# Second layer's attention: float32 probabilities as stationary operand, output normalised per token and then transposed

## The edit

The exponential is written once, in float32, to one of three buffers, and is not split. The value product now has the probabilities as the stationary operand (128 keys x 128 queries) and V with a column of ones as the moving one (33 columns), both plain float32: 16 such matmuls per head in place of 8 fp32r ones of 512 columns. The output has tokens on partitions, with the denominator beside it; VectorE inverts and multiplies for two heads at a time. Four heads' output is then transposed by TensorE, split by ScalarE and VectorE out of PSUM, and used by the output product as before. The round trip of the denominators through DRAM goes. The low parts of the Q and K stacks move from VectorE to GpSimd. V is no longer split. At the end of a sequence the transposes of the next sequence stand behind the third output product in place of between the earlier ones. Counts of semaphores follow.

```diff
+O_TURN = 3
 T_ORDER = [(0, 0), (0, 1), (1, 0), (1, 1), (0, 2)]
 for _h in range(H):
     T_ORDER += [x for x in ((_h + 2, 0), (_h + 2, 1), (_h + 1, 2)) if x[0] < H]
+    if _h % HG == 1 and _h > HG:
+        T_ORDER.append(((_h - HG) // HG, O_TURN))
+T_ORDER.append((KC - 1, O_TURN))
...
-        VS = r(16384, TT, H * 96)
-        VSH = VS.rearrange("p t (h c) -> p t h c", c=96)
...
-        PTH = [r(at, TT, S) for at in (27136, 36864)]
-        PTL = [r(at, TT, S) for at in (29184, 38912)]
-
+        PT = [nc.alloc_sbuf_tensor_at(f"probabilities_T_{i}", [P, TT, S], F32, offset=arena_at + 4 * (16384 + 2048 * i))[:] for i in range(3)]
+        VF = nc.alloc_sbuf_tensor_at("values", [P, TT, H, HD + 1], F32, offset=arena_at + 4 * 27136)[:]
...
-            def denominators(n, h):
-
-
-                g, q = h // HG, h % HG
-                sp.wait_ge(c_ocp, H * n + h + 1)
-                sp.dma_start(den_rows[g % 2, q:q + 1, :], SLD[h % 4][32:33, :]).then_inc(c_den[q], 16)
-                if q == HG - 1:
-                    since(sp, c_deni, KC * n + g - 1)
-                    for s_ in c_den:
-                        sp.wait_ge(s_, 16 * (KC * n + g + 1))
-                    sp.dma_start(DEN[:, g % 2], den_rows[g % 2].rearrange("q (p i) -> p q i", i=S // P)).then_inc(c_dencp, 16)
-                    sp.wait_ge(c_deni, KC * n + g + 1)
-                    sp.dma_start(inv_rows[g % 2].rearrange("q (p i) -> p q i", i=S // P), DENI[:, g % 2]).then_inc(c_denst, 16)
-                    sp.wait_ge(c_denst, 16 * (KC * n + g + 1))
-                    since(sp, c_on, KC * n + g)
-                    for r_ in range(HG):
-                        sp.dma_start(RC[HD * r_:HD * r_ + HD], inv_rows[g % 2, r_].partition_broadcast(HD)).then_inc(c_rcld, 16)
...
+                def stack_low(h):
+
+                    cols = slice(h * HD, (h + 1) * HD)
+                    for x, (src, st, lo) in enumerate(((QF, QS[h % 2], slice(64, 96)), (KF, KS[h % 2], slice(32, 64)))):
+                        pool.wait_ge(c_sth, 2 * (H * n + h) + x + 1)
+                        pool.tensor_tensor(st[:, :, lo], src[:, :, cols], st[:, :, 0:HD].bitcast(F32), ALU.subtract).then_inc(c_stl, 1)
+
                 for h in range(H):
-                    for t in range(TT):
-
-                        if t % 2 == 0:
-                            pool.wait_ge(c_exp, 64 * n + TT * h + t + 1)
-                        else:
-                            pool.wait_ge(c_phd, 32 * n + 2 * h + t // 2 + 1)
-                        pool.tensor_tensor(PTL[h % 2][:, t], PE[t], PTH[h % 2][:, t].bitcast(F32), ALU.subtract).then_inc(c_pl, 1)
-                    if h == H - 2:
-                        nxt = after(phase, n, last)
-                        if nxt:
-                            rstd(seq(*nxt))
+                    stack_low(h)
+                nxt = after(phase, n, last)
...
-                    for x, (src, st, _, lo) in enumerate(halves):
-                        dve.wait_ge(c_stack, 4 * (H * n + h) + x + 1)
-                        dve.tensor_tensor(st[:, :, lo], src[:, :, cols], st[:, :, 0:HD].bitcast(F32), ALU.subtract).then_inc(c_stack, 1)
...
-                def sum_head(h):
-
-                    g, q = h // HG, h % HG
-                    if q == 0:
-                        since(dve, c_ol, KC * n + g - 1)
-                    dve.wait_ge(c_ocp, H * n + h + 1)
-                    dve.tensor_tensor(OA[g % 2][HD * q:HD * (q + 1)], PS[64:96, 5, :], SLD[h % 4][0:HD], ALU.add).then_inc(c_oadd, 1)
-
-                def invert(g):
-
-                    dve.wait_ge(c_dencp, 16 * (KC * n + g + 1))
-                    since(dve, c_denst, 16 * (KC * n + g - 1))
-                    dve.reciprocal(DENI[:, g % 2], DEN[:, g % 2]).then_inc(c_deni, 1)
-
-                def normalise(g):
-                    dve.wait_ge(c_rcld, 64 * (KC * n + g + 1))
-                    dve.wait_ge(c_oadd, H * n + HG * (g + 1))
-                    dve.tensor_tensor(OA[g % 2], OA[g % 2], RC, ALU.mult).then_inc(c_on, 1)
+                def normalise(p):
+
+                    dve.wait_ge(c_o, H * n + 2 * p + 2)
+                    dve.wait_ge(c_on, 8 * n + p)
+                    heads = PS[:, 5, 0:2 * TT * (HD + 1)].rearrange("p (h t c) -> p h t c", t=TT, c=HD + 1)
+                    dve.reciprocal(DENI[:, p % 2].unsqueeze(3), heads[:, :, :, HD:HD + 1]).then_inc(c_deni, 1)
+                    dve.wait_ge(c_deni, 8 * n + p + 1)
+                    if p % 2 == 0:
+                        since(dve, t_done, transposes_c(n, p // 2, O_TURN) - TURN_TRANSPOSES[PC])
+                    out = O[:, :, 2 * HD * p:2 * HD * (p + 1)].rearrange("p t (h d) -> p h t d", d=HD)
+                    dve.tensor_tensor(out, heads[:, :, :, 0:HD], DENI[:, p % 2].unsqueeze(3).broadcast_to([P, 2, TT, HD]), ALU.mult).then_inc(c_on, 1)
...
-                    dve.tensor_tensor(OTL[g], OA[g % 2], OTH[g].bitcast(F32), ALU.subtract).then_inc(c_ol, 1)
-
-                def v_low(t):
-                    dve.wait_ge(c_vhi, TT * n + t + 1)
-                    dve.tensor_tensor(VSH[:, t, :, 0:HD], PS[:, QKV_BANK[8 + t], :].rearrange("p (h d) -> p h d", d=HD),
-                                      VSH[:, t, :, 64:96].bitcast(F32), ALU.subtract).then_inc(c_evac, 1)
-
-                def prob_hi(h, t):
-                    dve.wait_ge(c_exp, 64 * n + TT * h + t + 1)
-                    if t == 1:
-                        since(dve, c_o, H * n + h - 1)
-                    dve.tensor_copy(PTH[h % 2][:, t], PE[t]).then_inc(c_phd, 1)
+                    dve.tensor_tensor(OTL[g], PS[:, 6 + T_USE[g, O_TURN] % 2, :], OTH[g].bitcast(F32), ALU.subtract).then_inc(c_ol, 1)
...
-                    since(act, c_pl, 64 * n + e - 3)
-                    if h == 0 and t == 0 and first:
-                        act.wait_ge(m_lo[PB], FC * B)
                     if t == 0:
-                        since(act, c_o, H * n + h - 1)
-                    if t % 2 == 0:
-
-                        act.activation(PTH[h % 2][:, t], PS[:, 2 + e % 3, :], ACT.Exp, scale=SCALE1)
-                    act.activation(PE[t], PS[:, 2 + e % 3, :], ACT.Exp, scale=SCALE1).then_inc(c_exp, 1)
-
-                v_hi(0)
-                v_hi(1)
+                        since(act, c_o, H * n + h - 2)
+                    act.activation(PT[h % 3][:, t], PS[:, 2 + e % 3, :], ACT.Exp, scale=SCALE1).then_inc(c_exp, 1)
...
+                def attn_hi(g):
+                    act.wait_ge(t_done, transposes_c(n, g, O_TURN))
+                    act.activation(OTH[g], PS[:, 6 + T_USE[g, O_TURN] % 2, :], ACT.Identity).then_inc(c_oh, 1)
...
-                def attend(h, t):
-
-                    if t == 0:
-                        since(pe, c_oadd, H * n + h)
-                    pe.wait_ge(c_pl, 64 * n + TT * h + t + 1)
-                    v = VS[:, t, 96 * h:96 * h + 96]
-                    pe.matmul(PS[0:96, 5, :], v, PTH[h % 2][:, t], start=t == 0, stop=False)
-                    mm = pe.matmul(PS[0:96, 5, :], v, PTL[h % 2][:, t], start=False, stop=t == TT - 1)
-                    if t == TT - 1:
+                def attend(h, tiles):
+
+                    if h % 2 == 0 and tiles[0] == 0:
+                        since(pe, c_on, 8 * n + h // 2)
+                    if tiles[0] == 0:
+                        pe.wait_ge(c_exp, 64 * n + TT * h + TT)
+                    for i in tiles:
+                        at = (TT * (h % 2) + i) * (HD + 1)
+                        for t in range(TT):
+                            mm = pe.matmul(PS[:, 5, at:at + HD + 1], PT[h % 3][:, t, P * i:P * i + P], VF[:, t, h, :], start=t == 0, stop=t == TT - 1)
+                    if tiles[-1] == TT - 1:
                         mm.then_inc(c_o, 1)
+
+                def transpose_o(g):
+
+                    use = T_USE[g, O_TURN]
+                    bank_free(use - 2)
+                    pe.wait_ge(c_on, 8 * n + 2 * g + 2)
+                    for t in range(TT):
+                        mm = pe.transpose(PS[:, 6 + use % 2, P * t:P * t + P], O[:, t, P * g:P * g + P], ID_F[:])
+                    mm.then_inc(t_done, 1)
...
                 out_product(0, range(TT))
-                attend(H - 1, 0)
-                if nxt:
-                    pe.wait_ge(t_evac, 48 * n + 48)
-                    transpose_x(*nxt, range(2))
-                attend(H - 1, 1)
-                out_product(1, range(2))
-                if nxt:
-                    transpose_x(*nxt, range(2, KC))
-                attend(H - 1, 2)
-                out_product(1, range(2, TT))
-                attend(H - 1, 3)
+                attend(H - 1, range(TT))
+                out_product(1, range(TT))
+                transpose_o(KC - 1)
                 out_product(2, range(TT))
+                if nxt:
+                    bank_free(len(T_ORDER) - 2)
+                    bank_free(len(T_ORDER) - 1)
+                    transpose_x(*nxt, range(KC))
                 if not last:
```

(168 more changed lines are left out.)

16 lines of the change are left out of this document (1 added, 15 removed).

## The program it belongs to

```python
xn = layer_norm(x, norm1_g, norm1_b) * (1 + scale_msa) + shift_msa
q, k, v = heads(xn @ Wq), heads(xn @ Wk), heads(xn @ Wv)      # (B, 16, 512, 32)
q = q * cos + rotate_half(q) * sin
k = k * cos + rotate_half(k) * sin
attn = jnp.einsum('bhnd,bhmd->bhnm', q, k) * scale
attn = jax.nn.softmax(attn, axis=-1)
out = jnp.einsum('bhnm,bhmd->bhnd', attn, v)
out = out.transpose(0, 2, 1, 3).reshape(B, N, C) @ Wo
x = x + gate_msa * out
xn = layer_norm(x, norm2_g, norm2_b) * (1 + scale_mlp) + shift_mlp
x = x + gate_mlp * (gelu(xn @ W1) @ W2)
```

## Baseline

| | |
|---|---|
| time, median of 2 runs | 3309.71 us (3307.32 to 3312.1) |
| span of the profiled execution | 3307.8 us |
| TensorE matmul busy | 3096.5 us (94%) |
| VectorE busy | 1704.9 us (52%) |
| ScalarE busy | 1323.9 us (40%) |
| GpSimd busy | 1017.2 us (31%) |

### Profiler output for the unedited kernel

The page is one execution under the profiler, slowest core; times in us unless marked ns, Lnnn a source line. Parts: engine busy times, 40 slices in busy tenths (PEclk is TensorE's granted clock), DMA queues, the critical chain, the costliest instruction groups (busy, mean ns, idle before and its releaser), DMA issues.

```text
span 3307.8 us, 43126 instructions
## 1 busy us (share of the span) xinstructions
PE 3096.5 (94%) x14029; PEld 2355.0 (71%) x14029; DVE 1704.9 (52%) x3193; ACT 1323.9 (40%) x2341; POOL 1017.2 (31%) x775
## 2 busy tenths in 40 slices
PE   7999999999999999888888898989898899999998
PEld 4788876788888887665656565656565788888887
DVE  4344444422222224879796969797978532222221
ACT  1232322233233332647473848484747222222221
POOL 0010010011111111666575758585847000000000
PEclk9999999999999999999999999999999999999999
DMA  5312122311111111010101010101001411111100
GB/s 184 121 46 78 41 90 73 118 42 41 41 41 41 41 54 52 19 36 21 53 7 49 7 49 20 36 23 34 23 33 24 140 48 41 41 41 41 41 21 21
DMA packets 130508, 163.49 MB, mean 49 GB/s; under 512 B 40656, under 2 KB 57272, under 8 KB 130376
## 3 DMA queue, kind: packets, MB, share of 16 engines
q1 hardware_dynamic: 130376, 162.05, 14.9%
HBM read 127.88 MB, written 34.14 MB: 49 GB/s over the span
## 4 chain that ended last, share of the span: by engine, by line
PE 70%; DVE 19%; issue 5%; ACT 2%; DMA 2%; POOL 1%; SPq 1%; DVEq 0%; ACTq 0%; POOLq 0%
PE psum L1045 21%; PE psum L1047 20%; PE psum L1046 20%; DVE row_max_heads L756 7%; DVE pe_operands L745 3%; DVE work L771 2%; DVE pe_operands L798 2%; PE psum L1068 2%; PE psum L1094 2%; PE psum L1314 1%; PE psum L1296 1%; PE psum L1315 1%; DVE work L568 1%; DVE pe_operands L674 1%; POOL work L425 1%
## 5 line engine op out<-in xcount | busy, mean ns | idle before, releaser
L1045 PE MATMUL psum<-pe_operands 128*128 128x512 f32 x3200 | 1265.3, 395 | 37.1 <-DVE pe_operands L674 12.5
L1046 PE MATMUL psum<-pe_operands 128*128 128x512 f32 x3200 | 1251.8, 391 | 0.0
L1047 PE MATMUL psum<-pe_operands 128*128 128x512 f32 x3200 | 1251.6, 391 | 0.0
L453 POOL TENSOR_TENSOR pe_operands<-work,pe_operands 128x512 fp32r<-128x512 f32 x512 | 688.4, 1372 | 245.7 <-DVE pe_operands L798 128.2
L1045 PEld LDWEIGHTS psum<-pe_operands 128*128 128x128 f32 x3200 | 604.1, 189 | 186.8 <-DVE pe_operands L674 15.9
L674 DVE TENSOR_TENSOR pe_operands<-work,pe_operands 128x512 fp32r<-128x512 f32 x256 | 188.0, 734 | 1010.0 <-ACT pe_operands L944 1010.0
L1047 PEld LDWEIGHTS psum<-pe_operands 128*128 128x128 f32 x3200 | 603.7, 189 | 128.2
L1046 PEld LDWEIGHTS psum<-pe_operands 128*128 128x128 f32 x3200 | 605.0, 189 | 122.8
L425 POOL TENSOR_TENSOR work<-work 128x512 f32<-128x512 f32 x128 | 167.9, 1337 | 724.4 <-DVE work L701 403.2
L756 DVE TENSOR_REDUCE row_max_heads<-psum 128x1 f32<-128x512 f32 x512 | 336.9, 681 | 17.0 <-PE psum L1296 13.5
L1002 ACT ACTIVATE work<-psum 128x512 f32<-128x512 f32 x512 | 300.1, 617 | 36.1 <-PE psum L1306 35.4
(11 more groups left out here) (92 smaller groups left out, 2781.5 us busy)
## 6 DMA issues: line engine op xcount, KB each, us to landing
work<-in_x SPq DMA_DIRECT2D x16, 1024.0 KB, 6.4
work<-x_after_a SPq DMA_DIRECT2D x16, 1024.0 KB, 6.7
weight_stage<-in_W SPq DMA_DIRECT2D x64, 256.0 KB, 3.0
work<-x_after_b SPq DMA_DIRECT2D x16, 1024.0 KB, 5.6
work<-x_after_c SPq DMA_DIRECT2D x16, 1024.0 KB, 6.2
conditioning_weights<-in_Wc SPq DMA_DIRECT2D x6, 2048.0 KB, 11.5
work<-gates SPq DMA_DIRECT2D x32, 256.0 KB, 6.1
x_after_a<-work SPq DMA_DIRECT2D x8, 1024.0 KB, 4.4
```

Of the source, the lines that this page charges most:

```text
L453: pool.tensor_tensor(PTL[h % 2][:, t], PE[t], PTH[h % 2][:, t].bitcast(F32), ALU.subtract).then_inc(c_pl, 1)
L1045: pe.matmul(out, xh, wh, start=start, stop=False)
L1046: pe.matmul(out, xh, wl, start=False, stop=False)
L1047: return pe.matmul(out, xl, wh, start=False, stop=stop)
```

## Forecast, written ahead of the run

The prediction took TensorE to limit each second-layer head at 5.5 us in place of 6.40, with zero change outside the heads: 128 heads x 0.9 us = 115 us, 3310 - 115 = 3195 us, range 3130 to 3270.

## Timing with the edit

The kernel now needs 13.8% more time.

| | before | changed |
|---|---|---|
| time, median of 2 runs | 3309.71 us | 3766.05 us (3747.86 and 3784.24) |
| ratio, 95% interval | | 1.138 (1.132 to 1.144) |
| span of the profiled execution | 3307.8 us | 3745.8 us |
| mean granted TensorE clock | 0.975 | 0.868 |
| VectorE busy | 1704.9 us | 1300.3 us |

The kernel became 14% slower, though VectorE, ScalarE and GpSimd all work less. Of its two runs the slower one had the lower mean clock (0.857 against 0.868). The page of the changed kernel shows where to look: TensorE and its weight loads are busy in every slice, and the clock row has fives and sixes where the kernel before had nines throughout. Two more lines of the page show the new value product.

What follows compares the result with a forecast made beforehand.

Steps and rivals of the forecast that it cites:

- VectorE and GpSimd are relieved: Second layer's attention heads: GpSimd loses four subtractions, VectorE two probability casts and the head sum, leaving VectorE roughly 4.7 to 5.0 us.
- The prediction's list of VectorE's work before: Per head of 6.40 us: maxima 2.7, stack casts 1.7, probability casts 0.9, head sum 0.7, small operations about 0.8 us.
- A record of the value product costs 0.07 to 0.085 us: TensorE, second layer's heads: 32 float32 records a head at that spacing, 2.1 to 2.7 us, replacing eight matmuls of 1.8 us.
- A head takes 5.5 us: Second layer's attention: a head falls from 6.40 to 5.5 us, limited by TensorE at 4.8 to 5.4 plus a little for order.
- the 0.9 us a head, 115 us in all: Second layer's attention: saving forecast over 128 heads, taking the kernel from 3310 to 3195 us.
- Outside the heads the change counts zero: Between sequences: the denominators' round trip goes, but transposes ahead of projections expose about 5 us of ScalarE work; net zero.
- The rival, loads that cost 0.14 us and a kernel of 3400 us: Value product: float32 weight loads do not overlap, 4.5 us a head, head 7.1 us; slower was given 0.08 overall.

## Review

### Why the prediction was wrong

The prediction was 3195 us (3130 to 3270), faster; the measured time is 3766 us, 14% slower than before.

**The main cause of the measured outcome, which no step named:** TensorE's granted clock falls to 1.2 GHz in the heads of the second layer and stays there for 68 to 181 us of each sequence, in most for about 115 of 213 us. A head takes 6.35 us at 2.4 GHz and 11.84 us at 1.2 GHz. At the ratio of the two, 942 us of low clock cost an estimated 942 x (1 - 6.35/11.84) = 437 us, of the 456 measured. It is shown by an experiment: with the moving operand of the value product widened from 33 to 128 columns, the weights and the order of the work left as they were, the clock stayed at 0.992 on the mean and the kernel took 3328 us in four runs, 438 us less. With 64 columns it took 3463 us in one run. The kernel before waited on TensorE more often (2.3 to 3.3 us between two sequences, up to 2.0 us in the heads) and had low stretches too, but none in this layer over 7 us; its mean clock there was 0.94 to 0.96. Its value product streamed 512 columns a matmul, which fits, but no run isolates that. The prediction took every TensorE duration from rows at full clock and did not ask whether the new mixture would hold it.

**VectorE and GpSimd are relieved: right, and by more than was said.** VectorE was to need 4.7 to 5.0 us a head. It is now busy for 3.4 of 6.35 us and waits for TensorE: its four maxima take 2.6 us and its stack casts 0.5, where they had taken 1.7 beside a busy GpSimd. GpSimd fell from 5.2 to 0.9 us. The prediction's list of VectorE's work before adds up to 6.8 us in a period of 6.40, of which the trace has 6.2 busy, since neighbouring records overlap; nothing hung on that.

**A record of the value product costs 0.07 to 0.085 us: wrong, the mis-sized term of the sum.** Sixteen take 1.70 to 1.75 us at full clock, 0.11 each, and 0.20 to 0.21 each at half. That makes 3.45 us a head in place of 2.1 to 2.7 (32 times 0.07 is 2.2). The low figure came from transposes with 8 rows of 128 columns as weights; the trace also had float32 transposes with full 128 x 128 weights, eight in 1.04 us with a tail of 0.27, 0.11 apart, which was the nearer row. The cost does not come from the moving side, for it is the same with 33 or 128 moving columns (1.75 and 1.76 us for sixteen), nor from the type, for with the product in fp32r a record took 0.11 us too. That leaves the load of 128 x 128 weights as the likely price, which is argued: no run changed the weights alone. The Trainium skill, in "TensorE: Matmul & The Clock Gate", section "LDWEIGHTS (loading the stationary operand)", gives a load's time as its number of columns over 1.2 GHz, 107 ns for 128. The trace agrees at full clock for 128 x 128 weights. At half clock it has 0.20 us, and the transposes with 8 rows of weights came 0.07 us apart, and neither is what the formula gives.

**A head takes 5.5 us: wrong even without the clock.** It took 6.35 us at full clock, against 6.40 before: 3.45 for the value product and 2.9 for the rest of TensorE's work, which the prediction had at about 2.7. The old limit was exchanged for TensorE's at the same height, and the 0.9 us a head, 115 us in all, were not there to be had: with the clock held by the 128-column operand, the kernel was 20 us slower than the one before.

**Outside the heads the change counts zero: nearly right.** With the clock held, a sequence takes 160.5 us (from one wait behind the output's transposes, ending at 1733.98 us, to the next at 1894.46) against 157.6 us before (seven sequences in 1102.9 us, from the end of one wait ahead of the next sequence's transposes at 1452.06 us to that at 2554.96), 2.9 us more, near those 20 us over eight sequences; the heads are no longer than before.

**The rival, loads that cost 0.14 us and a kernel of 3400 us, had the right place and a milder price.** It looked at the weight loads, which cost 0.11 us and not 0.14, but at one speed of the clock. That at half clock a record takes 0.20 us and everything else on TensorE is longer too was not in it.

**Waits of TensorE are a share at most.** In the changed kernel seven of the eight long stretches begin within 3 us behind a wait, six of them behind one of 1.4 to 1.6 us that follows a transposition of the output. With those transposes moved behind the heads the clock still fell in every sequence, once after 73 us in which TensorE was never idle, and the kernel took 3664 us. With the 128-column operand the clock fell behind the same wait in six sequences and was back after a few microseconds each time. So a wait can set when the clock falls, and the work around it whether it stays low.

### What to carry to other kernels

Making the large operand stationary and the small one moving turns matmul time into weight-load time: count 0.11 us for every record with 128 x 128 weights at full clock, whatever the few columns behind it cost, and two such records for each plain float32 product (16 products a head left 32). Ask of each stretch what keeps TensorE's clock at 2.4 GHz; a change that replaces long moving operands by short ones can leave the engine 100% busy and still halve its clock. Padding the moving operand from 33 to 128 columns left sixteen records at 1.76 us and brought the clock back here, and it is a cheap experiment that tells such a clock problem from others.

### What the runs showed of the hardware that was not expected

The clock fell to 1.2 GHz while TensorE was without a gap: in the kernel with the transposes moved it was busy in all of the 73 us from 1985 to 2058 us, and then fell. The Trainium skill, in "TensorE: Matmul & The Clock Gate", section "What's actually happening", lets the lower rate follow an idle stretch; here the records were dense and most of them short, so busy records alone do not hold the clock. Once low it stayed so for up to 181 us of nearly unbroken records in the changed kernel, and came back where 512-column matmuls follow each other. Which property of the short records lets the clock fall, and when, stays open: the same work fell after as few as one and as many as thirteen heads.

A VectorE cast of 128 x 256 to fp32r takes 284 ns, but in the kernel before one that started with a GpSimd subtraction at 1847.6 us took 1459 ns and ended 0.15 us behind it. Of its 256 such casts 70 took over 0.4 us, and all of these started while a GpSimd instruction ran; the median is 286 ns. With the four subtractions a head gone, the casts took 291 ns each.
